# Two operands' sums and their rounding at other places of the engines' orders, in a gated MLP and an output layer with adapters

## Chip, cores and metric

The kernel runs on one core of one Trainium2 chip. The metric is the device time of one execution in microseconds (us). The kernel before took 1618.82 us (median of 3 runs, 1617.94 to 1619.67).

## What is computed

The input is x, 8 sequences of 256 tokens and width 1024, in fp32. Two layers follow, each with a residual:

```python
gate = x @ W_gate.T + lora(A_gate, B_gate, adapter of the sequence)   # F = 2752
up   = x @ W_up.T   + lora(A_up, B_up, adapter of the sequence)
act  = silu(gate) * up
x    = x + act @ W_down.T + lora(A_down, B_down)
# second layer: top-2 of 8 small experts, chosen per token from logits with a bias for the sequence's language
x    = x + x @ W.T + 2.0 * (gated sum of rank-16 expert terms)
```

The result has to be exact to fp32, which TensorE does not multiply at full rate. So each operand is split in two, a rounded part ("hi", type fp32r) and the rest ("lo"), and every product takes three passes: hi*hi, hi*lo and lo*hi.

## The kernel before, in words

**Tiling.** The tokens go in two halves of 1024, one after the other. In each half three stages run: GATE (gate and up together, 22 pairs of weight tiles), DOWN (12 pairs: 3 groups of 4 over the depth, the last group 3 deep where the others are 4) and OUT (5 pairs). Every pair of 2x2 blocks is multiplied by a Strassen-like scheme with seven products instead of eight. They are called 1, 2, 5, 6, 7, 4 and 3, and a step is written (p, j): product j of pair p. A product is 12 matmuls of 128x128 by 512 columns (9 in the last group of DOWN), 2.72 us at full clock.

**Operands.** Products 5, 6, 7 and 4 need sums of input blocks (`x_sum`, two VectorE instructions of 128x1024 each), and every operand of x needs a hi part (ScalarE, `round_x`) and a lo part (VectorE, `split_x`, which waits for ScalarE's). Once made, they serve all pairs of the stage. Sum 6 overwrites what sum 5 made, and sum 4 reads sum 6. The weights' sums (`weight_sum`, for j = 5, 6, 7, 3) are made on VectorE, and each weight block has a hi part on ScalarE (`round_w`) and a lo part on VectorE (`split_w`), four steps ahead of TensorE.

**Orders.** Each engine works through a list that is written out: `ORDER` gives TensorE's steps, and ScalarE and VectorE loop over the same list with their own work attached to a step. In GATE and OUT they do at step (p, j): ScalarE `keep` for j = 1, 6, 7 (copies the bank, which the next product of the same bank waits for, line 1019), then `ahead` (the weight four steps on), then the rounding that `PREPARE` puts there. VectorE does `take_v` for j = 6, then `ahead`, then `prepare`, which is the sums and the splits of one operand. Operand 6 is at (0, 2) in GATE and (1, 1) in OUT, 7 at (1, 2) and (1, 5), 4 at (0, 6) and 3 at (1, 6).

GATE opens with steps (0,1) (0,2) (1,1) (1,2) (0,5) (1,5) (0,6) (1,6) (0,7) (1,7) (0,4) (1,4) (0,3) (2,1) (1,3) (2,2) (2,5), and then the four rank terms of pair 1 (line 931). OUT opens with (0,1) (1,1) (0,5) (1,5) (0,2) (1,2) and the same from (0,6) to (0,3); then come the transposes of the router's logits (line 960).

**GATE's rank terms** need this chain: `take_b(0)` on VectorE, `mask_ranks` on ScalarE (line 1019, xr from xb with scale_of), a weight, the other `mask_ranks`, a weight, `round_ranks`, `keep(2,1)`, and on VectorE `split_ranks` and `split_lb` (lbw).

**GATE to DOWN.** The activations are combined into variants by `make_t(half, i, j)` (i = 0 to 10, in the order j = 5, 7, 6, 4), stored to DRAM by GpSimd and loaded again by SyncE as operands of DOWN. The last ones are made during DOWN: number 9 at DOWN's steps 1 (j = 7), 2 (j = 6) and 3 (j = 4). GpSimd stores each as it comes, in a fixed order; (9, 4) is followed by three of number 10 that need nothing more.

**SyncE's queue** is one list too. After the operands of group 0 it has (lines 746 to 754):

```python
sp.wait_ge(t_made, made_no(half, FT // 2 - 2, 4))
for s in range(SEQ_HALF):
    sp.dma_start(ad_raw[:, s, :, :].rearrange("p t r -> p (t r)"), one(a_down, of[s])).then_inc(ad_in, 16)
for g in range(LAST_GROUP):
    load_w(half, DUO_PAIRS * g + 2)
    load_w(half, DUO_PAIRS * g + 3)
```

The wait is for `make_t(half, 9, 4)`, as `ad_raw` lies where its operand was. A load of `load_w` (line 707) fills two of the four slots of `stage`, in DOWN one pair's weights, 1024 KB (768 KB in the last group), and waits until the pair two before is split (`slot_free`). One store of a variant (line 585) is 256 KB, one load of `a_down` 176 KB.

**DOWN** goes by duos of pairs: (0,1) (0,2) (1,1) (1,2) (0,5) (1,5) (0,6) (1,6) (0,7) (1,7) (0,4) (1,4) (0,3) (1,3), which are steps 0 to 13, then the adapter's product `ldown_part` (line 887, 32 matmuls into ex), then (2,1) as step 14. Each product is added to xr by `evict` on VectorE (line 1358); product 7 of a pair waits for the evict of its 6, 4 for that of its 7. `ldown_part` waits for `split_ad` on VectorE, which is at step 10 and behind `round_ad` on ScalarE at step 9. VectorE splits at step n the weight of step n + 4: at step 10 that of (2,1), at step 12 that of (3,1).

**`sum_schedule`** places each `weight_sum` behind the split of a weight: (p, 5) up to two steps ahead of its own product. In DOWN `(8, 5)` stands behind the split of (7,4), `(10, 5)` behind that of (9,3).

Of the kernel before, what the change touches and what calls it, by code (L numbers as in the profile page):

```python
# [123 lines left out]
def sum_schedule(steps):  # L124

    at, made = [[] for _ in steps], []
    number = {step: n for n, step in enumerate(steps)}
    for n in range(len(steps)):
        for p, j in steps[n + 1:n + 3]:
            behind = {5: (p - 2, 3), 6: (p, 5), 7: (p, 5), 3: (p, 6)}.get(j)  # L130
            if behind and (p, j) not in made and number.get(behind, -1) <= n:
                at[n].append((p, j))
                made.append((p, j))
    return at, made
# [11 lines left out]
SUMS, SUM_ORDER = zip(*(sum_schedule(list(s)) for s in STEP))  # L146
# [78 lines left out]
PREPARE = ({(0, 2): 6, (1, 2): 7, (0, 6): 4, (1, 6): 3}, {}, {(1, 1): 6, (1, 5): 7, (0, 6): 4, (1, 6): 3})  # L225
# [73 lines left out]
def cond_resid_kernel(nc, x_t, w_gu, w_down, a_gu, b_gu, a_down, b_down, w_out, a_exp, b_exp, w_route,  # L299
                      adapter_of, language_of, identity, seq_scale, expert_no, out):  # L300
    with ExitStack() as ctx:
# [715 lines left out]
        def _(sc):  # L1017
# [222 lines left out]
            for half in range(HALVES):  # L1240
                for kind, p, j in ORDER[GATE]:
                    g = pair_no(half, GATE, p)
                    if kind == "P":
# [9 lines left out]
                        if (p, j) in PREPARE[GATE]:  # L1253
                            round_xs(half, GATE, PREPARE[GATE][(p, j)])
# [23 lines left out]
                for kind, p, j in ORDER[DOWN]:  # L1278
                    if kind == "P":
                        at = STEP[DOWN][(p, j)]  # L1280
                        if at == BEGIN_LAST + 5:
                            round_ldown(half)
                        ahead(half, BEFORE[DOWN] + at)
                        if at in (50, 52):
                            round_b_down(half, at // 2 - 25)
                        if at in (9, 16, 45):
                            round_ad(half, (9, 16, 45).index(at))
                        at -= BEGIN_LAST
                        if at == 7:
                            minus_ldown(half)  # L1290
                        if at in (16, 17, 18, 19):
                            round_x(half, OUT, 1, at - 16)
                        if at in (24, 26):
                            round_x(half, OUT, 5, at // 2 - 12)
                        if at == 27:
                            round_x(half, OUT, 2, 0)
                            round_x(half, OUT, 2, 1)
                    elif kind == "L" and p == LAST_GROUP:
                        scale_low(half)
                for kind, p, j in ORDER[OUT]:  # L1300
                    g = pair_no(half, OUT, p)
                    if kind == "P":
# [6 lines left out]
                        if (p, j) in PREPARE[OUT]:  # L1309
                            round_xs(half, OUT, PREPARE[OUT][(p, j)])  # L1310
# [42 lines left out]
        def _(dve):  # L1353
# [109 lines left out]

            def prepare(half, st, of):

                if of != 3:
                    x_sums(half, st, of)
                split_xs(half, st, of)
# [254 lines left out]
            for half in range(HALVES):  # L1723
                for kind, p, j in ORDER[GATE]:
                    if kind == "P":
                        if j == 6:
# [12 lines left out]
                        if (p, j) in PREPARE[GATE]:  # L1739
                            prepare(half, GATE, PREPARE[GATE][(p, j)])  # L1740
# [28 lines left out]
                for kind, p, j in ORDER[DOWN]:  # L1769
                    if kind == "P":  # L1770
# [9 lines left out]
                        if at in (2, 3):  # L1780
                            make_t(half, FT // 2 - 2, 6 if at == 2 else 4)
# [4 lines left out]
                        if at in (10, 17, 46):  # L1786
                            split_ad(half, (10, 17, 46).index(at))
# [21 lines left out]
                for kind, p, j in ORDER[OUT]:  # L1809
                    if kind == "P":  # L1810
                        if (p, j) == (2, 6):
                            split_h(half)
                        if j == 6:
                            take_v(half, OUT, p)
# [4 lines left out]
                        if (p, j) in PREPARE[OUT]:  # L1819
                            prepare(half, OUT, PREPARE[OUT][(p, j)])  # L1820
# [104 lines left out]
```

## Time and profile before

| | |
|---|---|
| median of 3 runs | 1618.82 us |
| the profiled execution | 1620.78 us, of which the span 1619.1 us |
| TensorE matmul busy | 1584.4 us (98%) |
| VectorE busy | 1168.5 us (72%) |
| ScalarE busy | 668.0 us (41%) |
| GpSimd busy | 144.4 us (9%) |
| mean granted clock of TensorE | 0.996 |

The span is the time from the first to the last instruction on the core; 1.7 us of the execution lie outside it. PE is TensorE, DVE VectorE, ACT ScalarE, POOL GpSimd, SP SyncE (SPq its DMA queue). A name such as xb or chain is a tensor of the program; `out<-in` names what an instruction writes and reads. In the second half of the tokens every place lies about 798 us later.

### The profile page before, as it was taken

How to read it: one execution, taken by the hardware profiler on the slowest of the kernel's cores; microseconds unless marked ns; L12 is line 12 of the kernel's file. 1: busy time of each engine (PE TensorE's matmuls, PEld its weight loads, DVE VectorE, ACT ScalarE, POOL GpSimd, SP SyncE). 2: the span in 40 equal slices, each digit the busy share in tenths (PEclk: the TensorE clock that was granted, in tenths of full speed). 3: DMA queues.
4: the chain of work that ended last, by engine and by line, in shares of the span. 5: the costliest groups of instructions: out<-in, count | busy, mean ns of one | idle time of the engine just before them, and what ended most of it. 6: DMA issues, size and time to landing. Idle time of an engine off the chain costs nothing. (4 is left out here: it accounts for less than half of the span.)

```text
span 1619.1 us, 19938 instructions
## 1 busy us (share of the span) xinstructions
PE 1584.4 (98%) x6904; PEld 1296.9 (80%) x6904; DVE 1168.5 (72%) x1810; ACT 668.0 (41%) x1096; POOL 144.4 (9%) x234
## 2 busy tenths in 40 slices
PE   7999999999999999999999999999999999999999
PEld 5788888888878888777877888888888788877787
DVE  7876666666697968798597666666666979687964
ACT  5643333333352524344365433333335424242532
POOL 4001000000010000000200010000010000000010
PEclk9999999999999999999999999999999999999999
DMA  6335333333455534224632343333335655323243
GB/s 199 102 111 208 107 108 107 108 107 108 153 213 188 182 103 145 91 97 164 132 90 77 107 173 111 110 111 111 108 108 201 217 185 176 88 100 128 93 111 71
DMA packets 99926, 211.01 MB, mean 130 GB/s; under 512 B 9810, under 2 KB 42834, under 8 KB 99826
## 3 DMA queue, kind: packets, MB, share of 16 engines
q1 hardware_dynamic: 79248, 147.48, 27.3%
q0 software_dynamic: 20576, 62.25, 12.5%
q8 instruction: 56, 0.92, 0.2%
q14 instruction: 44, 0.36, 0.1%
q10 hardware_dynamic: 2, 0.00, 0.0%
HBM read 152.54 MB, written 60.03 MB: 131 GB/s over the span
## 5 line engine op out<-in xcount | busy, mean ns | idle before, releaser
L917 PE MATMUL chain<-xv_hi,wv_hi 128*128 128x512 f32 x864 | 341.9, 396 | 21.1 <-ACT xb L1019 11.2
L1355 DVE TENSOR_TENSOR wv_lo<-stage,wv_hi 128x512 fp32r<-128x512 f32 (+1 forms) x312 | 210.4, 676 | 199.8 <-ACT wv_hi L1019 199.1
L917 PE MATMUL chain<-xv_lo,wv_hi 128*128 128x512 f32 x864 | 339.4, 393 | 0.0
L917 PE MATMUL chain<-xv_hi,wv_lo 128*128 128x512 f32 x864 | 339.1, 392 | 0.0
L1019 ACT ACTIVATE wv_hi<-stage 128x512 fp32r<-128x512 f32 (+1 forms) x312 | 192.4, 619 | 339.1 <-PE cd L917 105.8
L1355 DVE TENSOR_TENSOR wv_lo<-sums,wv_hi 128x512 fp32r<-128x512 f32 (+1 forms) x234 | 158.5, 677 | 136.7 <-ACT wv_hi L1019 136.7
L1019 ACT ACTIVATE wv_hi<-sums 128x512 fp32r<-128x512 f32 (+1 forms) x234 | 144.1, 618 | 241.7 <-PE chain L869 95.6
L917 PEld LDWEIGHTS chain<-xv_hi,wv_hi 128*128 128x128 f32 x864 | 163.8, 190 | 60.4 <-ACT xb L1019 14.2
L1019 ACT ACTIVATE xb<-chain 128x512 f32<-128x512 f32 x171 | 101.9, 596 | 221.4 <-PE chain L917 117.7
L917 PEld LDWEIGHTS chain<-xv_hi,wv_lo 128*128 128x128 f32 x864 | 163.9, 190 | 35.0
L917 PEld LDWEIGHTS chain<-xv_lo,wv_hi 128*128 128x128 f32 x864 | 164.2, 190 | 34.1
L869 PE MATMUL chain<-xv_hi,wv_hi 128*128 128x512 f32 x352 | 139.4, 396 | 8.1 <-DVE xr L1358 8.1
L869 PE MATMUL chain<-xv_lo,wv_hi 128*128 128x512 f32 x352 | 137.9, 392 | 0.0
L869 PE MATMUL chain<-xv_hi,wv_lo 128*128 128x512 f32 x352 | 137.6, 391 | 0.0
L917 PE MATMUL cd<-xv_hi,wv_hi 128*128 128x512 f32 x320 | 125.3, 391 | 0.4 <-DVE xb L1358 0.4
L917 PE MATMUL cd<-xv_lo,wv_hi 128*128 128x512 f32 x320 | 124.8, 390 | 0.0
L917 PE MATMUL cd<-xv_hi,wv_lo 128*128 128x512 f32 x320 | 124.7, 390 | 0.0
L917 PE MATMUL bc<-xv_hi,wv_hi 128*128 128x512 f32 x304 | 119.0, 391 | 1.7 <-DVE xv_lo L1355 1.7
L917 PE MATMUL bc<-xv_lo,wv_hi 128*128 128x512 f32 x304 | 118.6, 390 | 0.0
L917 PE MATMUL bc<-xv_hi,wv_lo 128*128 128x512 f32 x304 | 118.5, 390 | 0.0
L1355 DVE TENSOR_TENSOR xv_lo<-xv_lo,xv_hi 128x1024 fp32r<-128x1024 f32 (+1 forms) x70 | 92.8, 1326 | 0.0
L585 POOL DMA_DIRECT2D act_dram<-xb x62 | 33.8, 545 | 628.5 <-DVE xb L1364 602.6
(151 smaller groups left out, 2501.9 us busy)
## 6 DMA issues: line engine op xcount, KB each, us to landing
stage<-w_gu SPq DMA_DIRECT2D x85, 512.0 KB, 4.4
xv_lo<-act_dram SPq DMA_DIRECT2D x28, 1024.0 KB, 5.9
act_dram<-xr POOLq DMA_DIRECT2D x92, 256.0 KB, 2.9
stage<-w_down SPq DMA_DIRECT2D x16, 1024.0 KB, 6.3
act_dram<-xb POOLq DMA_DIRECT2D x62, 256.0 KB, 2.3
xv_lo<-act_dram SPq DMA_DIRECT2D x14, 768.0 KB, 4.6
xb<-lb_dram SPq DMA_DIRECT2D x132, 64.0 KB, 4.4
xr<-x_t SPq DMA_DIRECT2D x32, 256.0 KB, 5.4
```

Source lines behind the costliest of these rows:

```text
L585: pool.dma_start(act_dram[half, i, REGION[j]], variant(j, i)).then_inc(stored[j], 16)
L869: mm = nc.tensor.matmul(bank_of(DOWN, p, j), wv[w][:, n % WRING, k * P:(k + 1) * P], x_operand(j, a, k), start=opens and k == 0 and (w, a) ...
L917: mm = nc.tensor.matmul(out_bank, wv[w][:, n % WRING, k * P:(k + 1) * P], x_operand(j, a, k), start=opens and first, stop=last, skip_group ...
L1019: return nc.scalar.activation(dst, src, ACT.Copy, **kw)
L1355: return nc.vector.tensor_tensor(dst, whole, high.bitcast(F32), ALU.subtract)
```

## The change

Five things are placed elsewhere; no instruction is added or left out.

- `PREPARE` is cut in two tables, `SUM_AT` for the sums of x and `SPLIT_AT` for rounding and rest. Operand 4's sums stay at step (0,6). Its rounding goes to (1,6), on ScalarE behind `keep(1,6)` and one more weight, and its rest on VectorE to the start of step (1,6), ahead of `take_v`.
- Operand 3's rounding and rest go from (1,6) to (0,7), on VectorE behind one more weight and one weight sum.
- Operand 7's sums, rounding and rest go one step on (GATE (0,5), OUT (0,2)), behind one more weight.
- In DOWN the sum (p, 5) may stand only one step ahead of its product. All sums (p, 5) of DOWN move one place on: (0,5) behind the split of (1,2), (1,5) behind that of (0,5), (8,5) behind that of (8,1), (10,5) behind that of (10,1), and so on.
- In DOWN `make_t` of (9, 6) and (9, 4) go from steps 2 and 3 to steps 7 and 8, and `round_ad` and `split_ad` of group 0 from steps 9 and 10 to 11 and 12.

```diff
--- before.py
+++ after.py
@@ -121,14 +121,16 @@
     return at
 
 
-def sum_schedule(steps):
+def sum_schedule(steps, opening):
+
 
     at, made = [[] for _ in steps], []
     number = {step: n for n, step in enumerate(steps)}
     for n in range(len(steps)):
         for p, j in steps[n + 1:n + 3]:
             behind = {5: (p - 2, 3), 6: (p, 5), 7: (p, 5), 3: (p, 6)}.get(j)
-            if behind and (p, j) not in made and number.get(behind, -1) <= n:
+            near = j != 5 or (p, j) in steps[n + 1:n + 1 + opening]
+            if behind and near and (p, j) not in made and number.get(behind, -1) <= n:
                 at[n].append((p, j))
                 made.append((p, j))
     return at, made
@@ -143,7 +145,7 @@
              for s, order in enumerate(ORDER))
 LORAS_BEFORE = (0, 0, len(LORA[GATE]))
 LORAS = len(LORA[GATE]) + len(LORA[OUT])
-SUMS, SUM_ORDER = zip(*(sum_schedule(list(s)) for s in STEP))
+SUMS, SUM_ORDER = zip(*(sum_schedule(list(s), 1 if st == DOWN else 2) for st, s in enumerate(STEP)))
 assert all(len(order) == 4 * n for order, n in zip(SUM_ORDER, PAIRS))
 CHAIN_PAIRS = PAIRS[GATE] + PAIRS[OUT]
 
@@ -222,7 +224,8 @@
 WRING = 4
 LBS = PAIRS[GATE] + PAIRS[OUT] - 1
 
-PREPARE = ({(0, 2): 6, (1, 2): 7, (0, 6): 4, (1, 6): 3}, {}, {(1, 1): 6, (1, 5): 7, (0, 6): 4, (1, 6): 3})
+SUM_AT = ({(0, 2): 6, (0, 5): 7, (0, 6): 4}, {}, {(1, 1): 6, (0, 2): 7, (0, 6): 4})
+SPLIT_AT = ({(0, 2): 6, (0, 5): 7, (1, 6): 4, (0, 7): 3}, {}, {(1, 1): 6, (0, 2): 7, (1, 6): 4, (0, 7): 3})
 V_PIECES = ({1: 0, 2: 4, 5: 8, 6: 10, 7: 12, 4: 14, 3: 16}, {}, {1: 0, 5: 4, 2: 6, 6: 10, 7: 12, 4: 14, 3: 16})
 VS = 18
 TS = 8
@@ -1250,8 +1253,8 @@
                             copy(buf(0, 1, 0), bank_a(GATE, 0)).then_inc(a_read, 1)
                         if half or (p, j) != first[0]:
                             ahead(half, STEP[GATE][(p, j)])
-                        if (p, j) in PREPARE[GATE]:
-                            round_xs(half, GATE, PREPARE[GATE][(p, j)])
+                        if (p, j) in SPLIT_AT[GATE]:
+                            round_xs(half, GATE, SPLIT_AT[GATE][(p, j)])
                         if (p, j) == (3, 6):
                             act_tail(half)
                         if (p, j) in ((0, 4), (1, 4)):
@@ -1283,8 +1286,8 @@
                         ahead(half, BEFORE[DOWN] + at)
                         if at in (50, 52):
                             round_b_down(half, at // 2 - 25)
-                        if at in (9, 16, 45):
-                            round_ad(half, (9, 16, 45).index(at))
+                        if at in (11, 16, 45):
+                            round_ad(half, (11, 16, 45).index(at))
                         at -= BEGIN_LAST
                         if at == 7:
                             minus_ldown(half)
@@ -1306,8 +1309,8 @@
                         if (p, j) == (0, 1):
                             round_x(half, OUT, 2, 2)
                             round_x(half, OUT, 2, 3)
-                        if (p, j) in PREPARE[OUT]:
-                            round_xs(half, OUT, PREPARE[OUT][(p, j)])
+                        if (p, j) in SPLIT_AT[OUT]:
+                            round_xs(half, OUT, SPLIT_AT[OUT][(p, j)])
                         if (p, j) == (1, 3):
                             round_expert(half, 1)
                         if j == 5 and p >= 3:
@@ -1461,12 +1464,6 @@
                 for i in range(2):
                     x_sum(half, st, j, i)
 
-            def prepare(half, st, of):
-
-                if of != 3:
-                    x_sums(half, st, of)
-                split_xs(half, st, of)
-
             def take_v(half, st, p):
                 g = pair_no(half, st, p)
                 x01 = buf(p % 2, 0, 1)
@@ -1723,6 +1720,8 @@
             for half in range(HALVES):
                 for kind, p, j in ORDER[GATE]:
                     if kind == "P":
+                        if (p, j) == (1, 6):
+                            split_xs(half, GATE, SPLIT_AT[GATE][(p, j)])
                         if j == 6:
                             take_v(half, GATE, p)
                             if 2 < p < PAIRS[GATE] - 1 and p % 2:
@@ -1736,8 +1735,10 @@
                             make_t(half, (p - 2) // 2 if p % 2 == 0 else (p - 3) // 2, 7 if p % 2 else 5)
                         if j == 6 and 2 < p < PAIRS[GATE] - 1 and p % 2:
                             make_t(half, (p - 3) // 2, 4)
-                        if (p, j) in PREPARE[GATE]:
-                            prepare(half, GATE, PREPARE[GATE][(p, j)])
+                        if (p, j) in SUM_AT[GATE]:
+                            x_sums(half, GATE, SUM_AT[GATE][(p, j)])
+                        if (p, j) in SPLIT_AT[GATE] and (p, j) != (1, 6):
+                            split_xs(half, GATE, SPLIT_AT[GATE][(p, j)])
                         if (p, j) == (2, 1):
                             split_ranks(half)
                         if (p, j) == (1, 3):
@@ -1777,14 +1778,14 @@
                         if at == 1:
                             act1(half, PAIRS[GATE] - 2)
                             make_t(half, FT // 2 - 2, 7)
-                        if at in (2, 3):
-                            make_t(half, FT // 2 - 2, 6 if at == 2 else 4)
+                        if at in (7, 8):
+                            make_t(half, FT // 2 - 2, 6 if at == 7 else 4)
                         if at == 9:
                             nc.vector.memset(ranks[:, :, P:P + P // 2].bitcast(F32), 0.0)
                             nc.vector.memset(ranks[:, :, 5 * P // 2:7 * P // 2].bitcast(F32), 0.0)
                             nc.vector.memset(ldown, 0.0).then_inc(ldown_cleared, 1)
-                        if at in (10, 17, 46):
-                            split_ad(half, (10, 17, 46).index(at))
+                        if at in (12, 17, 46):
+                            split_ad(half, (12, 17, 46).index(at))
                         if at in (12, 13):
                             if at == 12:
                                 act1(half, PAIRS[GATE] - 1)
@@ -1810,14 +1811,18 @@
                     if kind == "P":
                         if (p, j) == (2, 6):
                             split_h(half)
+                        if (p, j) == (1, 6):
+                            split_xs(half, OUT, SPLIT_AT[OUT][(p, j)])
                         if j == 6:
                             take_v(half, OUT, p)
                         ahead(half, BEFORE[OUT] + STEP[OUT][(p, j)])
                         if (p, j) in ((0, 1), (1, 1)):
                             split_x(half, OUT, 2, 2 * p)
                             split_x(half, OUT, 2, 2 * p + 1)
-                        if (p, j) in PREPARE[OUT]:
-                            prepare(half, OUT, PREPARE[OUT][(p, j)])
+                        if (p, j) in SUM_AT[OUT]:
+                            x_sums(half, OUT, SUM_AT[OUT][(p, j)])
+                        if (p, j) in SPLIT_AT[OUT] and (p, j) != (1, 6):
+                            split_xs(half, OUT, SPLIT_AT[OUT][(p, j)])
                         if (p, j) == (1, 3):
                             split_expert(half, 1)
                         if j == 5 and p >= 3:
```

## Rows read from the trace of the kernel before

**Rows 1.** First line of the page.

```profile
span 1619.1 us, 19938 instructions
```

**Rows 2.** Waits of TensorE by releaser: total us, times, longest us.

```profile
PE chain L917 <- ACT xb L1019: 11.2, 4, 3.2
```

**Rows 3.** TensorE restarts after idling: start us, us, instruction [idle before <-releaser].

```profile
43.99 0.50 PE L917 MATMUL chain<-xv_hi,wv_hi 128*128 128x512 f32 x1 [3.11 <-ACT xb L1019]
...
626.10 0.50 PE L869 MATMUL chain<-xv_hi,wv_hi 128*128 128x512 f32 x1 [0.29 <-DVE xr L1358]
...
663.77 0.50 PE L869 MATMUL chain<-xv_hi,wv_hi 128*128 128x512 f32 x1 [1.65 <-DVE xr L1358]
...
730.59 0.50 PE L917 MATMUL chain<-xv_hi,wv_hi 128*128 128x512 f32 x1 [3.20 <-ACT xb L1019]
...
842.06 0.50 PE L917 MATMUL chain<-xv_hi,wv_hi 128*128 128x512 f32 x1 [1.72 <-ACT xb L1019]
...
1424.37 0.50 PE L869 MATMUL chain<-xv_hi,wv_hi 128*128 128x512 f32 x1 [0.57 <-DVE xr L1358]
...
1462.31 0.72 PE L869 MATMUL chain<-xv_hi,wv_hi 128*128 128x512 f32 x1 [1.85 <-DVE xr L1358]
...
1530.67 0.79 PE L917 MATMUL chain<-xv_hi,wv_hi 128*128 128x512 f32 x1 [3.22 <-ACT xb L1019]
```

**Rows 4.** Timeline of ScalarE ahead of TensorE's restart at 43.99.

```profile
41.26 2.19 ACT L1019 ACTIVATE xv_hi<-xr 128x1024 fp32r<-128x1024 f32 x2 [3.39 <-DVE xr L1361]
43.35 0.58 ACT L1019 ACTIVATE xb<-chain 128x512 f32<-128x512 f32 x1
```

**Rows 5.** Timeline of three engines, first half's opening, 49 to 67 us.

```profile
49.90 0.68 DVE L1358 TENSOR_TENSOR xb<-xb,bc 128x512 f32<-128x512 f32 x1
...
51.09 1.82 ACT L1019 ACTIVATE xr<-xb,scale_of 32x256 f32<-32x256 f32 x4
...
58.10 0.60 ACT L1019 ACTIVATE xb<-chain 128x512 f32<-128x512 f32 x1 [0.19 <-PE chain L917]
...
65.19 0.68 DVE L1355 TENSOR_TENSOR lbw<-xb,lbw 32x512 fp32r<-32x512 f32 x1
...
66.07 0.40 PE L931 MATMUL cd<-ranks,lbw 96*128 96x512 f32 x1
```

**Rows 6.** Timeline, output stage of the first half: VectorE twice, then TensorE.

```profile
738.65 0.69 DVE L1355 TENSOR_TENSOR wv_lo<-sums,wv_hi 128x512 fp32r<-128x512 f32 x1 [0.83 <-ACT wv_hi L1019]
...
740.46 0.68 DVE L1358 TENSOR_TENSOR xb<-xb,ex 128x512 f32<-128x512 f32 x1
...
743.32 0.66 PE L960 MATMUL ex<-ident,xr 8*128 8x8 f32 x8
```

**Rows 7.** Timeline, down stage's start: VectorE, SyncE's DMA queue, TensorE.

```profile
480.75 0.68 DVE L1361 TENSOR_TENSOR xr<-xb,xr 128x512 f32<-128x512 f32 x1
...
481.67 1.98 SPq L750 DMA_DIRECT2D xb<-a_down  x4
...
486.87 3.33 SPq L707 DMA_DIRECT2D stage<-w_down  x2
...
491.96 0.68 DVE L1358 TENSOR_TENSOR xr<-xr,chain 128x512 f32<-128x512 f32 x1
...
502.34 0.39 PE L887 MATMUL ex<-xv_hi,ranks 128*128 128x512 f32 x1
```

**Rows 8.** Two stretches: us, busy us by engine, PEclk, DMA share, GB/s.

```profile
482.50:488.00 5.50, 4.31 (x19) 3.27 (x18) 5.50 (x9) 1.58 (x2) 1.39 (x3) 1.00 0.94 321
...
533.00:545.00 12.00, 12.00 (x55) 9.93 (x54) 10.55 (x14) 6.33 (x8) 0.00 (x0) 1.00 1.04 361
```

**Rows 9.** The loads of the down weights, line 707, all 24.

```profile
DMA to landing us min/median/max: 4.3/6.1/9.4
```

**Rows 10.** VectorE's timeline in the last group of the down stage.

```profile
662.56 0.56 DVE L1358 TENSOR_TENSOR sums<-stage 128x384 f32<-128x384 f32 x1 [2.83 <-DMA stage<-w_down]
```

**Rows 11.** The stretch around TensorE's restart at 730.59 (columns as in Rows 8).

```profile
730.00:740.00 10.00, 9.41 (x34) 7.61 (x35) 9.17 (x14) 6.19 (x11) 0.00 (x0) 0.83 0.46 149
```

## The prediction, made before the kernel after was seen

> **What bounds the kernel now.** I read the page first: the span is 1619.1 us [rows 1] and TensorE is busy for 98% of it, so only TensorE's idle places and its clock can be won. The waits of TensorE came next. Four waits for ScalarE's bank copy are the largest item, 11.2 us [rows 2]. The restarts say where they are [rows 3]: at 43.99 and 842.06, the seventh product-step of both GATE openings, (1,7), and at 730.59 and 1530.67, the same step of both OUT openings. The rest that this change touches are waits for VectorE's evictions in DOWN's last group: 626.10 and 663.77, and 1424.37 and 1462.31 in the second half. At two restarts the first matmul takes 0.72 and 0.79 us instead of 0.50; there the clock had fallen from its upper level (2.4 GHz) to its lower (1.2 GHz).
>
> Then I read the timeline of ScalarE ahead of 43.99 [rows 4]. The copy of bank (1,6) at 43.35 stands behind operand 4's rounding at 41.26, and that waited 3.39 us for VectorE's sums. TensorE had finished (1,6) long before. So the stall comes from the order alone.
>
> **Operand 4 and 3, GATE.** Now `keep(1,6)` is ahead of the rounding. It can run as (1,6) ends, and (1,7) follows (0,7) without a stall. The copy that now stands behind operand 4's rounding is `keep(0,7)`: it takes the old place, 43.35, and releases (0,4) at about 44.0. That is one product (2.72 us) ahead of the order before. VectorE does the same instructions in this stretch, permuted, with no idle time to gain, so `take_b(0)` still ends at 49.90 + 0.68 = 50.58 [rows 5]. What hangs on it moves little: `mask_ranks` began at 51.09 and can begin at 50.65 (0.44), and the 0.19 us that ScalarE waited at 58.10 goes too. So `split_lb` ends at 65.19 + 0.68 - 0.63 = 65.24 instead of 65.87, and the rank terms start at 65.3 instead of 66.07. TensorE, ready at 66.07 - 2.72 = 63.35, idles for 1.95 us there. Of 2.7 us won, 0.8 stay. Bounds: 0.4 (the start of `mask_ranks` alone) and 2.7. I take **-0.8 per half, -1.6**.
>
> **Operand 4 and 3, OUT.** The same exchange. The next fixed point is `take_b(1)`, which frees ex for the router's transposes. It ended at 740.46 + 0.68 = 741.14 [rows 6]. VectorE is full up to its 0.83 us wait at 738.65, and that wait was for ScalarE, in the end for TensorE; it goes. So `take_b(1)` ends at 740.3, and the transposes, TensorE being ready at about 739, start at 740.35 instead of 743.32: 3.0 us. The routing behind them on VectorE moves by as much. In this the fallen clock is contained: over 10 us the granted clock is 0.83, so 0.17 x 10 = 1.7 us [rows 11], and the new gaps (0.8 and 1.4 us, by the steps above) should not bring it down. **-3.0 per half, -6.0**; bounds -1.3 (clock falls anyway) and -4.0.
>
> **Operand 7.** One weight (0.6 us) is now ahead of its sums. The later weight was wanted anyway and the total up to (0,7) is the same; its cover is that (0,7) starts only when (1,6) ends. Nothing; up to 0.6 us an opening if the cover is gone.
>
> **Sums (p, 5) of DOWN.** At 662.56 VectorE waits 2.83 us in `weight_sum(10, 5)` for a load [rows 10], and the eviction of (9,7) stands behind it. Now the sum stands behind the split of (10,1), after that eviction. The gap of 1.65 at 663.77 goes, its counterpart of 1.85 too, and there the clock's 1.7. `weight_sum(8, 5)` does the same at 626.10 (0.29) and 1424.37 (0.57). Each restart costs 0.1 to 0.2 more (a first matmul of 0.50 where one in the stream takes 0.39 [rows 3, 7]). 1.65 + 1.85 + 0.29 + 0.57 + 1.7 + 4 x 0.2 = 6.9. **-6.9**; bounds -4.4 (no clock, no restart) and -7.5.
>
> **The last variants later.** This is the dear part. `make_t(9, 4)` ran at 480.75 and SyncE issued the `a_down` loads at 481.67 and the loads of pairs 2 and 3 from 486.87 on, when their slots came free [rows 7]. Now it stands at the end of step 8. VectorE has no idle time from step 1 to there; two variants go from ahead of it and come back ahead of it, and one sum (0.6, `weight_sum(1, 5)`, which stood in a wait before) is added, which leaves it where the eviction at 491.96 began. It ends at 492.65. SyncE's queue is in order: four `a_down` issues (1.98 us) from 492.9, then the pairs' loads at 494.9 and 495.3, the first of them 8 us later than before. GpSimd's four stores come with (9, 4) as before, so the burst is 4 x 176 KB, 4 x 256 KB and 2 x 1024 KB, 3.9 MB. In the burst before, 5.5 us at 321 GB/s, the engines were 94% busy, and full they move 361 [rows 8]. At 350 from 493.7 on (0.8 after the first issue, as in rows 7 and 8), the second pair's load lands at about 505.0. On VectorE `split_ad` (step 12) is behind the split of (3,1), which needs that load and ScalarE's rounding: 505.0 + 2.5 (0.6, 0.7 and 1.1 one after the other, with hand-overs) = 507.5. So `ldown_part` starts at 507.5 instead of 502.34: 5.2 us, a restart 0.1, and, as such a gap is far longer than those that ended in a fallen clock, 1.7 for that. **+7.0 per half, +14.0**. Bounds: nothing, if the load lands in the least time of rows 9, 4.3 us after issue (499.6, `ldown_part` at 502.1); +9.2 per half if the first pair's takes the longest, 9.4, and the second 2.9 more. I go by the burst before, the nearest row. That (0,7) no longer waits for its eviction gives nothing, since the later wait covers it.
>
> By the Trainium skill (DMA: Bandwidth & Descriptors, "Anatomy of one DMA"), a load takes about 2.0 us and its bytes at 436 GB/s, an estimate of 4.4 us for 1 MB; that would be the first rival below. The same page's "Rules for kernel authors" asks to issue a DMA early and wait late, which is what the move of the variants gives up.
>
> **Sum.** -1.6 - 6.0 - 6.9 + 14.0 = -0.5: a span of 1618.6 and an execution of 1620.3, against the profiled one's 1620.78. That one is 2.0 above the median, 1618.82, so I predict 1618.3. Less or more than 0.2% (3.2 us) is what a measurement can tell.
>
> **Rivals.**
> 1. *The loads don't queue.* Each lands 4.3 us after issue. For it: the least row. Against it: the burst before ran at full share. Then DOWN's start costs nothing: 1618.8 - 14.5 = 1604. Chance 0.08.
> 2. *Half of it.* GpSimd's stores take no share, 2.8 MB at 350 are 8 us: landing at 501.8, 3.2 us less per half, 1612. Chance 0.15.
> 3. *The first pair's load takes 9.4 us* [rows 9] behind the small ones: landing of the second at 507.2, +2.2 per half, 1622.7. It decides from a landing 1.9 us later than I take. For it: the burst is the densest mix of loads and stores. Chance 0.15.
> 4. *TensorE's clock falls at the new gaps*, above all at the 1.95 us ahead of GATE's rank terms: 1.7 each, 1620 to 1622. By the Trainium skill (TensorE: Matmul & The Clock Gate, Part 1) the place where the clock changes differs from run to run of one kernel. Chance 0.1.
>
> My forecast has 0.52; its own range is 1615.5 to 1621.5. Range: 1611 to 1623. Faster 0.26 (rivals 1 and 2 and a part of the forecast), same 0.55, slower 0.19.
>
> **What the profile after would show.** GATE and OUT: (1,7) without a wait, (0,4) behind a wait of up to 0.8 us for ScalarE's copy; a gap of about 1.9 and 1.4 us ahead of line 931's rank terms in the two halves, released by lbw; router's transposes 3 us nearer to OUT's start, released by xb. DOWN's start: `a_down` issued about 11 us later against the stage's start than before, ScalarE waiting some 5 us for stage from w_down, and TensorE idle 5 to 6 us ahead of line 887, released by ranks. Last group: no gap of 1.65. The prediction is wrong if the down loads land before 500, or if the clock stays full in that gap.

## The result and the profile after

The changed kernel takes **1623.19 us** (median of 12 runs, 1622.3 to 1624.23); the kernel before, on the same chip, 1619.1 us (12 runs, 1616.24 to 1623.16). The ratio is 1.0026, 95% interval 1.0017 to 1.0035: slower by 4.1 us, a little over what a measurement can tell. The prediction was 1618.3 us with a range to 1623.0; the time lies just outside it, on the side that it had given 0.19.

First the page, its first line and the engines' totals:

```profile
span 1622.3 us, 19938 instructions
...
PE 1582.6 (98%) x6904; PEld 1296.7 (80%) x6904; DVE 1167.5 (72%) x1810; ACT 667.4 (41%) x1096; POOL 143.6 (9%) x234
```

The span grew by 3.2 us against [rows 1]. The work is the same, so the next view is the waits of TensorE (waited for; us in total, times, longest):

```profile
PE ex L890 <- DVE ranks L1358: 14.8, 2, 7.5
...
PE chain L920 <- ACT xb L1022: 1.9, 3, 0.7
```

The 11.2 us for ScalarE's copy [rows 2] have become 1.9, and a wait of 14.8 us that did not exist has come, ahead of `ldown_part`, twice. (Lines are three further down than before: 887 is now 890, 1019 is 1022, 1355 is 1358.) TensorE's restarts of the kernel after, which answer to [rows 3, 5 to 7] (start, us, instruction, idle time ahead of it and its releaser):

```profile
44.41 0.50 PE L920 MATMUL chain<-xv_hi,wv_hi 128*128 128x512 f32 x1 [0.69 <-ACT xb L1022]
...
65.87 0.50 PE L934 MATMUL cd<-ranks,lbw 96*128 96x512 f32 x1 [1.92 <-DVE lbw L1358]
...
484.46 0.50 PE L872 MATMUL chain<-xv_hi,wv_hi 128*128 128x512 f32 x1 [0.57 <-DVE xr L1361]
...
508.69 0.80 PE L890 MATMUL ex<-xv_hi,ranks 128*128 128x512 f32 x1 [7.37 <-DVE ranks L1358]
...
735.92 0.50 PE L920 MATMUL chain<-xv_hi,wv_hi 128*128 128x512 f32 x1 [0.63 <-ACT xb L1022]
745.71 0.63 PE L963 MATMUL ex<-ident,xr 8*128 8x8 f32 x8 [1.16 <-DVE xb L1361]
...
1308.39 0.79 PE L890 MATMUL ex<-xv_hi,ranks 128*128 128x512 f32 x1 [7.46 <-DVE ranks L1358]
```

Both kernels issue the same 6904 matmuls in the same order, so the n-th of one can be set against the n-th of the other. The growth or loss of that difference is what each stretch cost or won, the predicted term beside it:

| stretch | half 0 | half 1 | both | predicted |
|---|---|---|---|---|
| program's first loads | +0.6 | | +0.6 | nothing |
| GATE opening | -1.1 | -1.3 | -2.4 | -1.6 |
| DOWN opening, to the end of ldown | +8.4 | +9.8 | +18.2 | +14.0 |
| DOWN's last group | -2.5 | -4.6 | -7.1 | -6.9 |
| OUT opening | -3.05 | -3.05 | -6.1 | -6.0 |
| sum | | | +3.2 | -0.5 |

Three of the terms are within 0.8 us of what was predicted. The miss is the DOWN opening. Its timeline in the kernel after: SyncE's queue, then ScalarE, then VectorE:

```profile
492.31 1.97 SPq L753 DMA_DIRECT2D xb<-a_down  x4
494.46 2.58 SPq L710 DMA_DIRECT2D stage<-w_down  x2
...
503.44 1.15 ACT L1022 ACTIVATE wv_hi<-stage 128x512 fp32r<-128x512 f32 x2 [12.34 <-DMA stage<-w_down]
504.50 1.09 ACT L1022 ACTIVATE ranks<-xb 128x128 fp32r<-128x128 f32 x5
506.27 1.15 ACT L1022 ACTIVATE wv_hi<-stage 128x512 fp32r<-128x512 f32 x2 [0.68 <-DMA stage<-w_down]
...
504.10 0.69 DVE L1358 TENSOR_TENSOR wv_lo<-stage,wv_hi 128x512 fp32r<-128x512 f32 x1 [7.78 <-ACT wv_hi L1022]
...
506.93 0.69 DVE L1358 TENSOR_TENSOR wv_lo<-stage,wv_hi 128x512 fp32r<-128x512 f32 x1 [0.34 <-ACT wv_hi L1022]
507.54 1.09 DVE L1358 TENSOR_TENSOR ranks<-xb,ranks 128x128 fp32r<-128x128 f32 x5
```

and the same stretch by windows (us; busy us of PE, PEld, DVE, ACT and POOL; granted clock; DMA share; GB/s):

```profile
493.00:494.00 1.00, 1.00 (x6) 0.85 (x5) 1.00 (x2) 0.00 (x0) 1.00 (x3) 1.00 0.65 126
494.00:504.00 10.00, 7.31 (x33) 5.72 (x31) 2.21 (x5) 0.56 (x2) 0.53 (x1) 1.00 1.05 344
504.00:505.00 1.00, 0.00 (x0) 0.00 (x0) 0.90 (x2) 1.00 (x5) 0.00 (x0) 1.00 0.88 277
505.00:506.00 1.00, 0.00 (x0) 0.00 (x0) 1.00 (x3) 0.59 (x3) 0.00 (x0) 0.58 0.08 29
506.00:512.00 6.00, 3.31 (x8) 2.64 (x9) 5.53 (x13) 1.15 (x2) 1.03 (x2) 0.50 0.00 0
```

The reader is to see three things. ScalarE waits 12.34 us for the first weight, with the rounding of the down A operand (`ranks<-xb`) behind it in its order. VectorE's split of that operand, at 507.54, stands behind two weights, the second of them rounded at 506.27. And TensorE's granted clock is 0.50 from 506 to 512, the lower level (1.2 GHz), so the first ldown matmul takes 0.80 us, where in [rows 7], in the stream, it took 0.39.

### The profile page after: what moved, and what is told of

Read it like the earlier page. It is cut to its first block and busy times, and to the rows that moved or that the text cites. A ratio compares the mean times of both kernels' runs of the same rounds, so it can differ in the third digit from the quotient of the medians.

```text
span 1622.3 us, 19938 instructions
## 1 busy us (share of the span) xinstructions
PE 1582.6 (98%) x6904; PEld 1296.7 (80%) x6904; DVE 1167.5 (72%) x1810; ACT 667.4 (41%) x1096; POOL 143.6 (9%) x234
```

## The experiments

Each kernel is given with its median, its ratio to the kernel before on the same chip and the 95% interval. Differences between two experiments, or to the changed kernel, are differences of their medians, often from different chips; the kernel before took between 1618.88 and 1619.72 us on them. In a diff or a profile, `...` stands for lines left out.

**1. Changed kernel, variants early again.**

```
-                        if at in (7, 8):
-                            make_t(half, FT // 2 - 2, 6 if at == 7 else 4)
+                        if at in (2, 3):
+                            make_t(half, FT // 2 - 2, 6 if at == 2 else 4)
```

> The changed kernel with one part undone: VectorE makes the last store variants at matmul steps 2 and 3 of the down stage again, as before, so that GpSimd's stores and SyncE's wait in front of the down stage's A and weight loads come some 5 us earlier. Theory A (the late variants are the whole loss, some +8.4 us in the first half and +9.8 us in the second, and the rest of the change gains 15.5 us): the idle time ahead of the first ldown matmul falls from 7.4 us to under 1.5 us in both halves, the low-clock stretches behind it fall back to about 3.4 us or none, and the time is about 1605 us (1603 to 1607). Theory B (the later rounding of the down A operand, which stays at steps 11 and 12 here, is what stalls ldown): the gap stays over 5 us and the time stays at 1621 to 1624 us.

1606.53 us, 0.9925 (0.9911 to 0.9938). The wait ahead of ldown is gone in both halves. Theory A holds: this part costs the changed kernel 16.7 us. It shows something else too, the first product behind VectorE's early variants:

```profile
486.50 0.50 PE L872 MATMUL chain<-xv_hi,wv_hi 128*128 128x512 f32 x1 [1.78 <-DVE xr L1361]
...
1277.00:1283.00 6.00, 4.79 (x14) 3.80 (x15) 5.44 (x9) 1.19 (x3) 0.00 (x0) 0.72 0.97 326
```

The wait at (0,7), 0.57 us in the changed kernel, is 1.78 in both halves here; in the second half the clock's mean is 0.72 over the 6 us around it. So the late variants do win something, about 1.2 us an opening.

**2. The kernel before, with that part alone** (variants at steps 7 and 8, `round_ad` and `split_ad` at 11 and 12).

```
-                        if at in (9, 16, 45):
+                        if at in (11, 16, 45):
...
-                        if at in (10, 17, 46):
+                        if at in (12, 17, 46):
```

> The kernel before with that one part alone: last store variants at steps 7 and 8, the first rounding and split of the down A operand at steps 11 and 12; operands and weight sums as before. Theory A (the part costs +18 us by itself, and it adds to the others): about 1636 us (1633 to 1639), with a gap of about 7 us ahead of the first ldown matmul in each half. Theory B (it costs so much only beside the moved sums and operands): 1623 to 1630 us. What the prediction on record said of this part, +14.0 us: 1633 us.

1637.77 us, 1.012 (1.0103 to 1.0137). Waits of TensorE:

```profile
PE ex L887 <- DVE ranks L1355: 15.4, 2, 7.9
PE chain L917 <- ACT xb L1019: 12.6, 5, 3.2
```

Theory A holds: the part costs 18.9 us by itself, not 14.0, and the same wait appears.

**3. Changed kernel, weights issued ahead of the wait.** SyncE's two `load_w` of pairs 2 and 3 go ahead of its waits for stores and variants; only the four `a_down` loads stay behind.

```
-                for j in (2, 3):
-                    sp.wait_ge(stored[j], stored_no(half, FT // 2 - 2))
-                sp.wait_ge(t_made, made_no(half, FT // 2 - 2, 4))
-                for s in range(SEQ_HALF):
...
                 for g in range(LAST_GROUP):
                     load_w(half, DUO_PAIRS * g + 2)
                     load_w(half, DUO_PAIRS * g + 3)
+                    if g == 0:
+                        for j in (2, 3):
+                            sp.wait_ge(stored[j], stored_no(half, FT // 2 - 2))
+                        sp.wait_ge(t_made, made_no(half, FT // 2 - 2, 4))
+                        for s in range(SEQ_HALF):
...
```

> The changed kernel, all its parts kept, but SyncE issues the two loads of the last group's down weights (1 MB each) before it waits for GpSimd's stores and for the variants, and only the four loads of the down A operand stay behind that wait. Theory A (the stall is the late landing of the first pair's weight load, held up in SyncE's order behind a wait that it does not need): the weights land before the rounding that wants them, the gap ahead of the first ldown matmul falls to under 2 us, and the time is about 1606 us (1604 to 1609). Theory B (the down A operand itself, which is rounded from what the waiting queue brings, is late by the same amount): the gap stays at 5 us or more and the time at 1620 to 1624 us. Theory C (the weights brought earlier share the bandwidth of the stage before and only shift the wait to a chain there): a new wait on weights in the steps before, 1610 to 1618 us.

1609.7 us, 0.994 (0.9927 to 0.9954), 0.7 above A's range; both waits ahead of ldown are under 2 us, as A has it, and no wait of C's kind appears. What is left ahead of ldown, 3.3 us in two waits, follows the A operand, which now lands last: issued at 493.52, rounded at 501.00. (The two loads are those of pairs 2 and 3, in the first group; the expectation calls them the last group's.)

**4. Changed kernel, 28 more matmuls in each half's gap.** They add work to the program; their bank is cleared by what follows.

```
+                if g == 0:
+                    pe.wait_ge(b_read, pair_no(half, GATE, PAIRS[GATE] - 1) + 1)
+                    for m in range(28):
+                        nc.tensor.matmul(ex[:, 0, :], xv[HI][:, REGION[3], m % KH, 0:P],
+                                         x_operand(3, HI, m % KH), start=True, stop=True)
```

> The changed kernel with 28 more matmuls ahead of the first ldown matmul of each half, on operands that are at hand and into a bank that ldown clears afterwards; they add work to the program, and lie in the idle time of 7.4 us there. Theory A (part of the loss is the low clock behind the gap: 6.8 and 10.2 us at half speed after it, where the kernel before showed one stretch of 3.4 us there): the gap in TensorE's work shrinks to under 3 us, the low stretches vanish or stay at 3.4 us, and the time falls by 3 to 5 us, to 1618 to 1620 us. Theory B (the matmuls behind the gap are held by VectorE's and ScalarE's splits and not by the clock): the clock stays up and the time stays at 1622 to 1624 us. If the fillers run into the moment at which the operand is ready, they delay it by at most a microsecond.

1620.34 us, 1.0006 (0.9997 to 1.0015), 2.9 us less than the changed kernel although it does more:

```profile
502.39 6.51 PE L883 MATMUL ex<-xv_hi 128*128 128x512 f32 x28
509.42 0.50 PE L896 MATMUL ex<-xv_hi,ranks 128*128 128x512 f32 x1 [0.52 <-DVE ranks L1364]
...
504.00:512.00 8.00, 7.48 (x33) 5.89 (x32) 6.70 (x15) 3.30 (x9) 0.30 (x1) 1.00 0.29 93
```

The granted clock stays at 1.00 with the gap filled. In the trace of the changed kernel the lower level cost 1.6 us in the first half and 2.8 in the second, 4.4 in all (the difference to the matmul of the same number before grows by that over the ldown matmuls); the median gave back 2.9, just under the 3 to 5 expected. The trace shows where a part of the rest went: set against the changed kernel's, the two openings with ldown win 2.2 and 2.9 us, but the clock falls behind the wait at GATE's rank terms in the first half, and 1.5 us are lost there.

**5. The kernel before, with the operand moves alone** (the loops that read the tables change with them, as in the change itself).

```
-PREPARE = ({(0, 2): 6, (1, 2): 7, (0, 6): 4, (1, 6): 3}, {}, {(1, 1): 6, (1, 5): 7, (0, 6): 4, (1, 6): 3})
+SUM_AT = ({(0, 2): 6, (0, 5): 7, (0, 6): 4}, {}, {(1, 1): 6, (0, 2): 7, (0, 6): 4})
+SPLIT_AT = ({(0, 2): 6, (0, 5): 7, (1, 6): 4, (0, 7): 3}, {}, {(1, 1): 6, (0, 2): 7, (1, 6): 4, (0, 7): 3})
```

> The kernel before with the operand moves alone (in the gate and output stages: the sums of operand 4 apart from its rounding, operand 7 one weight later at its split, operand 3 behind them); the down stage as before. Theory A (these moves gain what the changed kernel's trace shows in those two stages, 2.4 us over both gate halves and 6.1 us over both output halves): 1619 - 8.5 = about 1610.5 us (1609 to 1612). Theory B (the prediction on record: 1.6 and 6.0): 1611.4 us. Theory C (part of it came only with the shifted phase of the down stage): 1613 to 1617 us.

1610.44 us, 0.9952 (0.994 to 0.9965): 9.3 us less than the median beside it, 1619.72, 7.8 by the ratio. Theories A and B both hold within that, and the run can't tell them apart; C is out by the median, though the upper end of the interval (1614 us) reaches into it. In its trace the low clock at 1462 of [rows 3] is missing too, behind a wait of 1.26 us that was 1.85; nothing in the edit touches that place.

**6. The kernel before, with the later weight sum alone** (`opening` of 1 in DOWN).

```
-            if behind and (p, j) not in made and number.get(behind, -1) <= n:
+            near = j != 5 or (p, j) in steps[n + 1:n + 1 + opening]
+            if behind and near and (p, j) not in made and number.get(behind, -1) <= n:
```

> The kernel before with the later opening weight sum of the down pairs alone. Theory A (it gains the 7.1 us that the changed kernel's last groups show, and nothing else moves): 1612 us. Theory B (the sum, put next to the step that uses it, also lengthens a wait at the opening of the down stage, where the kernel with the early variants showed 1.78 us ahead of the product at 484 to 486 us and 1278 us against 1.17 before, and a low-clock stretch behind it in the second half): 1613 to 1615 us. Theory C (the gain hangs on the other parts): above 1616 us.

1617.75 us, 0.9989 (0.998 to 0.9998): a gain, but of 1.8 us by the ratio and not 7. A is out. By its time this is C (above 1616) and outside B's range, but the trace shows B's mechanism, a longer wait at (0,7) and a lower clock behind it:

```profile
488.77 0.50 PE L870 MATMUL chain<-xv_hi,wv_hi 128*128 128x512 f32 x1 [1.79 <-DVE xr L1359]
...
488.00:494.00 6.00, 5.22 (x16) 4.16 (x17) 5.83 (x10) 1.57 (x3) 0.00 (x0) 0.72 0.97 326
```

Matmul against matmul of the same number, the last groups gain 2.6 and 4.6 us here, the openings lose 0.6 and 0.4 us at (0,7) and 1.4 to the lower clock in the first half, and 2.5 more go to a low clock from 45 to 50 us, which the trace of before did not have there. That last one has no cause in the edit, and the trace of experiment 2, with the same GATE stage, has it at the same place; so a part of the small gain is where the clock fell in that run, and how much in the median stays open.

**7. Changed kernel, A operand rounded early, variants still late** (`round_ad` at step 9, `split_ad` at step 10; the loads come as late as in the changed kernel).

> The changed kernel with one part undone: ScalarE rounds the first quarter of the down A operand at matmul step 9 and VectorE splits it at step 10 again, ahead of the weight of the second duo; the last store variants stay late, and with them the loads. Theory A (the loads of A land some 4 us after their issue, at about 497 us, and it is only their rounding behind the late weight in ScalarE's order, 503.4 us, that holds ldown; the weights themselves are wanted only after the 16 ldown matmuls): the gap ahead of the first ldown matmul falls under 1.5 us, the first product of the next weight waits under 2 us, and the time is 1603 to 1609 us, although the loads are as late as in the changed kernel. Theory B (the weight's own landing holds TensorE whatever the order, as the prediction on record had it): the wait only moves to the next product, with 4 us or more of idle time there in each half, and the time is 1617 to 1624 us.

1617.39 us, 0.9987 (0.9978 to 0.9996), 5.8 us less than the changed kernel. The time is within B's range, but neither theory has the mechanism: the wait is not at the next product but still ahead of ldown, 4.15 us, though ScalarE is no longer in the way. VectorE shows why:

```profile
500.95 1.11 ACT L1022 ACTIVATE ranks<-xb 128x128 fp32r<-128x128 f32 x5 [8.91 <-DMA xb<-a_down]
...
504.65 0.69 DVE L1358 TENSOR_TENSOR wv_lo<-stage,wv_hi 128x512 fp32r<-128x512 f32 x1 [7.36 <-ACT wv_hi L1022]
505.26 1.09 DVE L1358 TENSOR_TENSOR ranks<-xb,ranks 128x128 fp32r<-128x128 f32 x5
...
506.41 0.50 PE L890 MATMUL ex<-xv_hi,ranks 128*128 128x512 f32 x1 [4.15 <-DVE ranks L1358]
```

The operand is rounded at 502 and its split waits behind the split of a weight that landed at 504. (ldown has 32 matmuls, not the 16 of the expectation.)

**8. The same, with VectorE's split put ahead of that weight.**

```
+                        if at == 10:
+                            split_ad(half, 0)
                         ahead(half, BEFORE[DOWN] + at)
```

> The kernel with late variants and the down A operand rounded at step 9 again (measured at 1617.4 us), with VectorE's split of that operand put ahead of the weight's split in its order at step 10. Theory A (of the 4.2 us still ahead of the first ldown matmul about 2.8 us is VectorE waiting for the late weight ahead of the split of A, and the rest is the A operand's landing at 501 us): the gap falls to 1 to 2 us, a wait of under 1 us may come at the next duo's first product, and the time is 1609 to 1613 us. Theory B (the weight's landing sets TensorE's time whatever the order of the two): the gap that leaves ldown comes back at the next product, 1616 to 1618 us.

1607.97 us, 0.993 (0.9917 to 0.9944). B is out. The time is 1 us under A's range, with a gap of 0.82 us here and 1.43 in the second half.

```profile
492.65 1.97 SPq L753 DMA_DIRECT2D xb<-a_down  x4
494.79 2.60 SPq L710 DMA_DIRECT2D stage<-w_down  x2
...
501.29 1.10 DVE L1358 TENSOR_TENSOR ranks<-xb,ranks 128x128 fp32r<-128x128 f32 x5 [4.63 <-ACT ranks L1022]
...
503.16 1.16 ACT L1022 ACTIVATE wv_hi<-stage 128x512 fp32r<-128x512 f32 x2 [1.91 <-DMA stage<-w_down]
...
502.44 0.50 PE L890 MATMUL ex<-xv_hi,ranks 128*128 128x512 f32 x1 [0.82 <-DVE ranks L1358]
```

This is the run that settles it. The loads are issued at the same times as in the changed kernel (492.65 against 492.31, 494.79 against 494.46), and the weight is rounded at 503.16 against 503.44. Yet 15.2 of the 16.7 us are back, since TensorE needs the weights only behind ldown's 32 matmuls (7.4 us, the next product at 509.83), and no wait follows there. The late loads cost little; the A operand behind the late weights, in the orders of ScalarE (5.8 us) and VectorE (9.4 us), costs the rest. Of this some 4.4 us are the clock's, which no longer falls behind the gap.

**9. Weights first, and variants at 6 and 7** (experiment 3 with the variants one step earlier).

> The kernel with the weight loads ahead of the wait (measured at 1609.7 us) with the last store variants one step earlier, at 6 and 7. Theory A (what is left of the stall there, 1.9 and 1.3 us ahead of the first ldown matmuls, is the landing of the down A operand, which follows the variants step for step): both waits fall under 0.5 us, the wait of 0.6 us at the product (0, 7) stays short, and the time is 1604 to 1607 us. Theory B (the A operand's landing does not follow the variants, but is held by the two weights of 1 MB ahead of it in the queue): the waits stay, 1609 to 1610.5 us.

1615.01 us, 0.9971 (0.9962 to 0.998), slower than experiment 3 and outside both ranges. The wait did not shrink, as B has it; it grew, to 5.4 us in two:

```profile
490.00 3.32 SPq L757 DMA_DIRECT2D xb<-a_down  x4
...
501.06 1.11 ACT L1023 ACTIVATE ranks<-xb 128x128 fp32r<-128x128 f32 x5 [3.88 <-DMA xb<-a_down]
```

Issued 3.5 us earlier, the A operand is rounded at the same time. It does not stand behind two weights, though: the trace has the first landed at 490.7, the second at 498.1 and the last of A at 501.0, in one burst with 1.3 MB of GpSimd's stores. That explains no gain. Of the 5.3 us that the time is longer, the traces (1.8 us between the two) show only a part: the profiled execution was the fastest of experiment 9 (1612.83) and the slowest of experiment 3 (1611.09). Why the medians lie so far apart stays open.

**10, 11 and 12. Operand 3 one product later in GATE**, on experiments 1, 9 and 8:

```
-SPLIT_AT = ({(0, 2): 6, (0, 5): 7, (1, 6): 4, (0, 7): 3}
+SPLIT_AT = ({(0, 2): 6, (0, 5): 7, (1, 6): 4, (1, 7): 3}
```

> The kernel with early variants (measured at 1606.5 us) with one edit more: in the gate stage operand 3 is split at the product (1, 7) instead of (0, 7), so that the first take of B and the mask and split of the first rank terms behind it come some 2 us earlier on VectorE. Theory A (the waits of 1.9 and 1.1 us ahead of the first rank terms, which follow the late split of the B operand, shrink to under 0.5 us): 1604 to 1605.5 us. Theory B (operand 3's split, now later, makes its own product (0, 3) wait, or the rank terms wait for another part of the same chain): no gain, 1606 to 1607.5 us.

1606.74 us, 0.992 (0.9906 to 0.9934): by the median the same as without it, though its trace lacks both waits for lbw (1.92 and 1.11 us in the changed kernel; a new one of 0.5 us is of B's kind) and its span is 4.9 us shorter. The profiled execution was the fastest here (1604.14) and the slowest in experiment 1 (1609.07), so the two spans overstate the gain; two of the five executions took 1604.2 us and three 1606.7 to 1607.3.

> The kernel of weights first and variants at 6 and 7, with operand 3 split one product later in the gate stage as well. If both edits work as their theories A say and add up: 1603 to 1606 us, the fastest of the kernels here; if the split of operand 3 gains nothing, the time of the kernel without it.

1610.61 us, 0.9948 (0.9934 to 0.9961), 4.4 us less than experiment 9, but above the 1603 to 1606 expected.

> The changed kernel with its late variants, with the first down A operand rounded at step 9 and split ahead of the weight at step 10 (measured at 1608.0 us), and operand 3 split at the product (1, 7) in the gate stage. Theory A (the two edits add up: the split of operand 3 took 1.9 and 1.1 us of waiting out of the trace in both kernels in which it was tried, though only one of them became faster by it): 1603 to 1606 us, the fastest of all. Theory B (the time saved at the rank terms is taken back by low-clock stretches that fall elsewhere): 1606 to 1609 us, the same as without it.

1604.15 us, 0.99 (0.9883 to 0.9917), 3.8 us less than experiment 8, as theory A has it, and the fastest of all: 14.8 us under the kernel before and 19.0 under the changed one. Against experiment 8's trace it wins 3.3 us, and not by the waits alone: behind the wait of 1.9 us at the rank terms the clock had fallen in the traces of experiments 1, 3, 4, 7 and 8 (mean 0.76 from 64 to 71 us), and without that wait it stays at 1.00 there. The largest waits of TensorE that are left, and ldown's:

```profile
PE chain L920 <- DVE xv_lo L1358: 6.0, 2, 5.7
PE chain L920 <- DVE wv_lo L1358: 2.9, 1, 2.9
...
PE ex L890 <- DVE ranks L1358: 1.9, 2, 1.0
```

## Why the prediction was wrong, step by step

- **Operand 4 and 3, GATE (-1.6): right in kind, low in size.** The wait at (1,7) went, (0,4) waits 0.69 us for the copy, and the rank terms wait 1.92 and 1.11 us. It won 2.4 us.
- **Operand 4 and 3, OUT (-6.0): right.** 3.05 us a half, with the clock at the upper level throughout; (0,4) waits 0.63 us and the transposes 1.16. The two terms together, alone on the kernel before, gave 7.8 us by the ratio (experiment 5).
- **Operand 7 (nothing): not contradicted.** No new wait appears at its place; no run had it alone.
- **Sums (p, 5) (-6.9): right in this kernel's trace, 7.1.** As an edit by itself it gave about 1.8 us (experiment 6). The sum of (1,5) now lies on a full stretch of VectorE ahead of (0,7). The prediction met it only among the late variants, where they relieve (0,7) and the price does not show; by itself the term lacked it. The term also took 1.7 us for the clock at 1462, which in experiment 5 stayed up without this edit. Alone, the three parts add up to +9.3 us (18.9 - 7.8 - 1.8); together they cost 4.1.
- **The last variants later (+14.0): the step that failed.** The mechanism was the predicted one, down to the wait for `ranks` and VectorE's two splits behind the second load; the size was 18.2. Two pieces make the 4.2 us. *The landing*: the prediction had it at 505.0 and ldown at 507.5, in the times of the kernel before. In the trace ScalarE starts on that load at 506.27 and ldown starts at 508.69, and as the work ahead of the stage came 0.6 us sooner, the load is 1.8 us later than forecast, 3.6 in both halves less 0.4 of smaller differences. *The clock*: 1.7 a half was taken, 1.6 and 2.8 were paid, 1.0 too few.
- **Where the landing's 1.8 us come from.** The prediction divided the whole burst by 350 GB/s and let the load land with its last byte. The middle bears the rate out, 344 GB/s from 494 to 504, but the edges do not: from 493 to 505 the windows hold 3.84 of the 3.87 MB, 320 GB/s in the mean. That is the 321 of the burst before [rows 8], which the prediction had raised to 350. The slow first microsecond (126 GB/s) costs some 0.5 us, the eleven behind it 0.4. The last 1.1 us lie behind 505: only 29 KB are left, yet the trace has the last of them moving until 505.76 and the last of the load's 16 landings at 506.19 (the first was at 504.95). Against this stand 0.2 us that the prediction had rounded up. By the Trainium skill (DMA: Bandwidth & Descriptors, "Anatomy of one DMA") the semaphore cannot be updated before the last byte is confirmed landed, and most of a fixed cost of about 2.0 us is that. The section is on DMAs that GpSimd issues; for this load of SyncE's the trace shows the same order, with 0.4 us from the last byte to the last landing.
- **From the terms to the time.** The measured median is 4.9 us over the predicted one: 4.2 from this term, less 1.1 by which the other three won more than forecast, 0.6 from the program's first loads, and 1.2 because the profiled execution lay 2.0 us over its median before and 0.8 after. The last two have no term in the prediction; they are where the first loads and the clock fell in the two profiled executions.
- **The rivals.** 1 and 2 are out: the loads queue, at a DMA share of 1.05. Rival 3 (1622.7) came close, in time and in mechanism: it had 9.4 us for the first load, and the trace has 8.9 (494.46 to the landing at 503.36, with ScalarE on it at 503.44); it had the second landed at 507.2, and in the same times (0.6 us later than the trace's) it landed at 506.8, 0.1 us short of the 1.9 from which it was to decide. With a chance of 0.15 it was underrated. Rival 4 had the clock fall at the rank terms. In the changed kernel's trace it did not (1.00 from 64 to 71 us), and both low stretches that cost extra lie behind ldown's gap; in five of the experiments it did.
- **What the profile was to show.** The gap ahead of ldown was to be 5 to 6 us and was 7.4; ScalarE was to wait some 5 us for the weights and waited 12.34.

The direction turned on these 4 us, because gains of 14.5 and a loss of 14.0 were set against each other: an error of 30% in one term was the whole answer. And the prediction's own step list held the better question, which it did not ask: `split_ad` is "behind the split of (3,1), which needs that load". Why should it be? With the rounding at step 9 and the split ahead of the weight's, the same late loads cost 15 us less.

## What to carry to other kernels

When a load becomes late, list what stands behind its first use in each engine's order and ask of each whether it needs that load: an operand that lands earlier belongs ahead of it. Here that order was worth 15 us, and the lateness itself, net of what the late variants win at (0,7), under 2 (experiment 8 against 1). Size a burst of loads by the mean over a whole burst that a trace shows (321 GB/s in [rows 8], 320 here), not by the rate in its middle (344 here), and count a load as landed with its last landing, here 1.2 us after the bulk of its bytes. Count a gap of over 7 us on TensorE at more than its length (1.6 and 2.8 us more here). An edit that gains beside another may not gain alone: put each on the kernel before before it is credited.

## What the hardware showed that was not expected

- The clock's loss behind equal gaps was not equal: after 7.37 us of idling 1.6 us were lost, after 7.46 us 2.8 us. With the gap filled by matmuls the granted clock stayed at 1.00.
- Idle time of under 2 us was followed by the lower level in some places and not in others. The wait at (0,7) in experiment 1 was 1.78 us in both halves; the mean clock around it was 0.72 in the second and 1.00 in the first. The wait at GATE's rank terms in the first half was 1.91 to 1.96 us in eight traces; from 64 to 71 us the mean clock was 0.76 in five of them (experiments 1, 3, 4, 7 and 8) and 1.00 in the other three (the changed kernel, 5 and 9).
- The last bytes of a load trail behind the rest: of the second 1 MB load in the burst at 494, the 16 landings spread from 504.95 to 506.19, and ScalarE, which needs them all, started at 506.27.
- The issue of a second 1 MB load right behind the first can take long: behind the four A loads and one weight it took 2.0 us in the changed kernel's first half (the two at 494.46 took 2.58) and 2.2 in the second, where the median of all 24 is 0.376.
